# A decoder layer on eight cores: block scales of the last quantisation made in two halves

## What was changed

The scales of the second batch are made by two calls over 32 blocks each, one for each half, in place of one call over 64. The first batch still has one call over 64. The semaphore that tells of finished inverses (`h_inv`) thus counts 1 for the first batch, 2 for half 2 and 3 for half 3, and the waits of VectorE and GpSimd on it are set to that. The order of the steps on VectorE is otherwise as it was.

```diff
                 def hidden_units(n):                     # GpSimd
                     b, f = n // 2, n % 2
-                    pool.wait_ge(s["h_inv"], b + 1)
+                    pool.wait_ge(s["h_inv"], max(n, 1))
...
-                def hidden_scales(b):
-                    dve.wait_ge(s["h_amax"], 2 * b + 2)
-                    block_scales(h_amax[:], 2 * HB, 1, h_sc8[:, b], b_inv[:]).then_inc(s["h_inv"], 1)
+                def hidden_scales(n, count):
+                    b, c = n // 2, slice(n % 2 * HB, (n % 2 + count) * HB)
+                    dve.wait_ge(s["h_amax"], n + count)
+                    block_scales(h_amax[:, c], count * HB, 1, h_sc8[:, b, c], b_inv[:, c]).then_inc(s["h_inv"], 1)
 
                 def hidden_units(n):                     # VectorE
...
-                    dve.wait_ge(s["h_inv"], b + 1)
+                    dve.wait_ge(s["h_inv"], max(n, 1))
...
-                hidden_scales(0)
+                hidden_scales(0, 2)
...
                 hidden_amax(2)
                 hidden(3)
                 hidden_amax(3)
-                hidden_scales(1)
+                hidden_scales(2, 1)
+                hidden_scales(3, 1)
                 hidden_units(2)
                 hidden_shifted(2)
                 hidden_shifted(3)
```

## The program it belongs to

```python
def fake_quant_nvfp4(x, global_scale):      # BLOCK = 16
    sh = x.shape
    xb = x.reshape(sh[:-1] + (sh[-1] // BLOCK, BLOCK))
    amax = jnp.max(jnp.abs(xb), axis=-1, keepdims=True)
    sc = jnp.clip(amax / FP4_MAX * global_scale, 0.0, FP8_MAX)
    sc8 = sc.astype(jnp.float8_e4m3fn).astype(jnp.float32)
    dq = sc8 / global_scale
    safe_dq = jnp.where(dq == 0.0, 1.0, dq)
    a = jnp.clip(jnp.abs(xb) / safe_dq, 0.0, FP4_MAX)
    q = jnp.sign(xb) * _FP4_VALS[jnp.digitize(a, _FP4_MIDS)]
    return (q * dq).reshape(sh)
...
hidden = jax.nn.silu(gate_out) * up_out     # 112 tokens x 1024 per batch
return nvfp4_linear(hidden, down_w, s_in_down[0])
```

## Baseline

| | |
|---|---|
| time, median of 3 runs | 143.84 us (141.79 to 143.93) |
| the profiled execution, its own time | 142.03 us |
| its span, slowest of 8 cores | 140.3 us (139.4 to 140.3) |
| TensorE matmuls busy | 112.1 us (80%) |
| VectorE busy | 104.2 us (74%), 213 instructions |
| GpSimd busy | 73.4 us (52%) |
| ScalarE busy | 59.4 us (42%) |
| second batch's scales, first operation begins | 126.86 us |
| last operation, the output of the second batch, begins | 137.56 us |

### Profiler output for the unedited kernel

How to read it: one execution, slowest core, us unless ns; L and a number is a source line. 1 busy time by engine, 2 the same in 40 slices (tenths; PEclk the granted TensorE clock), 3 DMA queues, 4 the chain that set the end, 5 groups by cost and what they waited for, 6 DMA issues and landing times.

```text
span 140.3 us, 2842 instructions; the slowest of 8 cores (139.4 to 140.3 us)
## 1 busy us (share of the span) xinstructions
PE 112.1 (80%) x1155; PEld 81.4 (58%) x1155; DVE 104.2 (74%) x213; ACT 59.4 (42%) x95; POOL 73.4 (52%) x64
## 2 busy tenths in 40 slices
PE   6979989979899896999885999969784241876952
PEld 6979568546556796756343657646363140646941
DVE  6644079949993895598799989999968696078851
ACT  3010464460432634479394643829921402263230
POOL 6600000005505149897999999913993822972120
PEclk9995999999999999999999999999999955599999
DMA  4799998100000000000000000000000000000011
GB/s 125 173 256 352 321 361 241 59 0 0 0 0 0 5 5 0 0 0 0 5 2 0 0 2 5 0 0 5 0 0 2 0 5 0 0 0 0 5 33 33
DMA packets 2405, 6.99 MB, mean 50 GB/s; under 512 B 265, under 2 KB 489, under 8 KB 2008
## 3 DMA queue, kind: packets, MB, share of 16 engines
q1 hardware_dynamic: 2386, 6.81, 15.8%
q10 hardware_dynamic: 6, 0.01, 0.0%
HBM read 6.58 MB, written 0.23 MB: 49 GB/s over the span
## 4 chain that ended last, share of the span: by engine, by line
POOL 36%; PE 22%; DVE 19%; issue 17%; ACT 3%; POOLq 1%
POOL pr L263 14%; POOL w_t L241 6%; POOL w_r L255 5%; POOL w_t L253 5%; PE W L976 4%; POOL q_w L246 3%; PE W L936 3%; DVE a_rden L473 2%; PE HO L936 2%; DVE w_amax L379 2%; PE HO L988 1%; POOL ctxT L276 1%; DVE w_inv L411 1%; PE scores L1033 1%; POOL rstd L235 1%
## 5 line engine op out<-in xcount | busy, mean ns | idle before, releaser
L241 POOL TENSOR_TENSOR w_t<-raw_w,w_inv 128x1024 f32<-128x1024 f32 x6 | 12.4, 2071 | 32.1 <-DVE w_inv L411 31.5
L263 POOL TENSOR_TENSOR pr<-ex_room,rden 125x896 f32<-125x896 f32 x12 | 22.7, 1914 | 5.2 <-DVE rden L504 5.2
L936 PE MATMUL W<-still 128*128 128x128 bf16 x174 | 14.4, 243 | 3.0 <-ACT downT L777 1.1
L246 POOL TENSOR_TENSOR q_w<-w_r,w_sc 128x1024 bf16<-128x1024 bf16 x6 | 12.4, 2075 | 7.0 <-DVE w_r L434 7.0
L936 PEld LDWEIGHTS W<-still 128*128 128x128 bf16 x174 | 12.4, 111 | 4.7 <-ACT downT L777 1.3
L500 DVE TENSOR_REDUCE den<-ex_room 125x56 f32<-125x896 f32 x12 | 12.9, 1077 | 1.1 <-ACT ex_room L803 1.0
L494 DVE TENSOR_REDUCE negmax<-scores 125x56 bf16<-125x896 f32 x12 | 12.9, 1079 | 1.0 <-PE scores L1134 1.0
L803 ACT ACTIVATE ex_room<-scores 125x896 f32<-125x896 f32 x12 | 11.1, 922 | 5.0 <-PE scores L1143 2.7
L936 PE MATMUL HO<-still 128*128 128x128 bf16 x181 | 12.8, 234 | 0.0
L1134 PE MATMUL scores<-qz,kT 64*125 64x224 f32 x96 | 12.3, 375 | 0.0
L936 PEld LDWEIGHTS HO<-still 128*128 128x128 bf16 x181 | 11.9, 106 | 0.1
(11 more groups left out here) (207 smaller groups left out, 250.5 us busy)
## 6 DMA issues: line engine op xcount, KB each, us to landing
raw_w<-ffn_w SPq DMA_DIRECT2D x3, 1024.0 KB, 13.7
aw<-a_w SPq DMA_DIRECT2D x4, 256.0 KB, 7.5
cw<-c_w SPq DMA_DIRECT2D x4, 256.0 KB, 12.4
ctxT<-ctx_t SPq DMA_DIRECT2D x2, 375.0 KB, 12.5
mask<-mask_t SPq DMA_DIRECT2D x1, 328.1 KB
xs<-x SPq DMA_DIRECT2D x1, 224.0 KB, 3.0
out<-xn SPq DMA_DIRECT2D x2, 112.0 KB, 1.9
w_t<-bias_cols ACTq DMA_DIRECT2D x1, 4.0 KB
```

Of the source, the lines that this page charges most:

```text
L241: pool.tensor_tensor(blocks(w_t[:, i % 2]), blocks(piece(raw_w, i)), spread(piece_blocks(w_inv, i), WC // BLK), ALU.mult).then_inc(s["w_t" ...
L246: pool.tensor_tensor(blocks(piece(q_w, i)), blocks(w_r[:, i % 2]), spread(piece_blocks(w_sc8, i), WC // BLK), ALU.mult).then_inc(s["w_q"], 1)
L263: pool.tensor_tensor(pr[:, kc, :, q].rearrange("p h t -> p t h"), ex[:, i % 4], rden[:, i].unsqueeze(2).to_broadcast([KP, HALF, H]), ALU.m ...
L936: pe.matmul(ps[:, 0:P], still[:], still[:], start=True, stop=True, skip_group_check=True)
```

## Forecast, written ahead of the run

The prediction took one serial chain, not any engine's throughput, as the bound: two sets at 3.2 us for one of 1.91 us add 1.3 us, against 143.84 us before. It forecast 144.7 us, range 142.9 to 145.8 us.

## Measured

New time over old: 1.0169, so slower.

| | before | after |
|---|---|---|
| time, median | 143.0 us (141.79 to 143.93, 4 runs) | 144.54 us (143.67 to 144.71, 4 runs) |
| ratio of after to before | | 1.0169, 95% interval 1.0096 to 1.0242 |
| profiled execution, its own time | 142.03 us | 144.52 us |
| its spans by core | 139.4 to 140.3 us | 138.2 to 142.8 us |

The kernel became slower, by 1.0 to 2.4% by that ratio.

What follows compares the result with a forecast made beforehand.

Steps and rivals of the forecast that it cites:

- Bound by one serial chain, with no overlap from the split: Second batch's scales to last matrix product: dependent waits without slack; both sets precede both scaling operations, no half starts earlier.
- The sum of +1.3 us from two sets of 1.60 us: VectorE's second-batch scales: two sets over 32 columns, 3.2 us together, replace one of 1.91 us, all on the path.
- The stages behind the scales shift as they are: From the scaling operations to the end: every stage only starts later, so the +1.3 us reaches the end unchanged.
- this loss: Last eight matmuls (1.07 us) at half clock after a longer idle stretch; example for over 2% slower, chance 0.06.
- Two levels some 2 us apart in the runs: Whole-kernel times spread from 141.79 to 143.93 us; a middle run on the lower level would read 143.1 us.
- The forecast of 144.7 us: Time predicted for the whole changed kernel, range 142.9 to 145.8 us; within 2% of before given chance 0.92.
- the first term: The second batch's scales on VectorE: two sets estimated at 3.2 us against 1.91 us for one, +1.3 us.

Runs made afterwards that it cites:

- second profile: The kernel before, run again unchanged as the measure of what moves with nothing changed; ratio 1.0027 (0.9926 to 1.0129).

## Looking back

### Why the prediction was right in its direction and range, and where a step missed

The main cause of the slower time: two serial sets of six small VectorE operations stand where one stood, and since both lie ahead of every operation that uses them, each stage behind starts some 0.77 us later on every core. From the second batch's last hidden values to the last output operation, it is 12.20 to 12.24 us before and 12.96 to 12.99 us after on the cores whose clock held. On the others a second cost comes on top. A fixed count of 76 matrix products, used nowhere, keeps TensorE busy ahead of the last transposes; this filler now ends 0.88 us too early, the clock falls to half, and the last eight products take 1.93 in place of 1.05 us. With the filler lengthened from 76 to 89 products this second cost was absent on all ten cores seen (those with a mean clock of 0.89 or more); with the filler shortened to 63 in the kernel before, it came up on five of eight without any change of the scales. An idle TensorE is thus shown to bring the fall; why some cores with the same idle stretch keep their clock stays open.

- *Bound by one serial chain, with no overlap from the split*: held. Neither scaling operation started between the sets, and the delay reached the end whole.
- *The sum of +1.3 us from two sets of 1.60 us*: right in kind, too large. The sets took 1.48 and 1.39 us, 0.95 us more than the one; the first began 0.11 us earlier because it needs only the first half's maxima, the second's first operation runs into the end of the first's reciprocal, and VectorE's scaling operation took 0.06 us less. This term is 0.77 us.
- *The stages behind the scales shift as they are*: this step failed. GpSimd's scaling operation shortened from 1.57 to 1.38 us, which swallowed the rest of its later start, and on 7 of 24 cores in three profiles of the changed kernel the last eight products nearly doubled, from 1.05 to 1.93 us. The prediction knew this loss, but only as what a result beyond 2% would need; it came on some cores as a part of the ordinary cost, and in the runs where such a core was the slowest it made 0.88 of 1.72 us.
- *Two levels some 2 us apart in the runs*: held, and explains why four runs gave 1.7%. Before had two runs of four at its upper level, which the ratio seems to leave out; after had three of four there. Within a level the change cost 0.78 us (upper) or 1.72 us (lower).
- *The forecast of 144.7 us*: its closeness to 144.54 us is luck. The sum of +1.3 us gives 143.1 us on the lower level of before and some 145.1 us on the upper, and neither is 144.7; the first term was too large, the second was left out, and the median of four runs depends on how many of them fall on each level.

### What to carry to other kernels

Cutting a short chain of small dependent operations in two helps only if something can start between the halves; here the half-size set still took 1.39 to 1.48 of 1.91 us. And wherever TensorE is kept busy by a filler of fixed length, a delay of the stage that follows needs the filler's length set anew: look at the idle stretch between the filler's last product and the next real one, and at the granted clock behind it, on all cores and not on the slowest alone.

### What the runs showed of the hardware

The two levels come from clock falls ahead of anything that the change touches, in either kernel. The clock by fortieths of the span (each digit is the granted clock in tenths of full speed), of core 1 and core 5 of the kernel before in its second profile and of core 0 of after:

```profile
PEclk9999999999999999999999999999999955599999
...
PEclk9995999999999999999999999999999955599999
```

```profile
PEclk9999955999999999999999999995999955569997
```

On the first of these cores, with no fall in the first 32 slices, the second batch's last hidden values begin at 122.5 us; on the second, with one in the fourth slice (11 to 14 us), at 125.2 us; on the third, with one in the sixth and seventh (18 to 25 us) and another in the 28th (96 to 100 us), at 127.1 us. Against core 5 of its own run the third was 3.0 us behind from 31 us on, and 4.6 us from 108 us on. At the second fall the same 20 filler products take 2.34 us on core 0 and 1.28 us on core 5:

```profile
97.68 2.34 PE L938 MATMUL W<-still 128*128 128x128 bf16 x20
```

```profile
94.24 1.28 PE L938 MATMUL W<-still 128*128 128x128 bf16 x20
```

All five profiled cores of this kind (mean clock 0.91), one of them in the kernel before with the shorter filler, fell in the sixth and seventh slices and again in the 28th. So clock falls ahead of the change decide up to 4.6 us of a core's span, more than the change does. Cores that fell in the third way, told by span and clock, were 26 of 293 in runs of before, 16 of 126 of after and 12 of 128 with the longer filler: no clear sign that the change makes them more frequent. What decides which core falls, early or at the end, was not tried.
